# Score and value products of a fused eight-core decoder: the keys, not the queries, split by head parity

### What is the reference?

```
x = ln(x + L0_attn(x))        # stage A, product 0: self attention, 16 heads, causal
x = ln(x + L0_xattn(x, ctx))  # stage A, product 1: heads of x against heads of ctx, causal
x = ln(x + L0_ffn(x))         # stage M: 16 experts (weighted q, k, v, then out)
x = ln(x + L1_attn(x))        # stage B: causal, 4 key heads shared by 16 query heads
x = ln(x + L1_xattn(x, ctx))  # stages C (keys) and B (queries): linear attention, relu features
x = ln(x + L1_ffn(x))         # stage F: gated, low-rank experts

# each of the first, second and fourth:
scores = einsum('bhqd,bhkd->bhqk', q, k) / sqrt(16);  scores = where(k > q, -inf, scores)
out    = einsum('bhqk,bhkd->bhqd', softmax(scores), v)
```

### What was edited?

The queries are held once and the keys twice, side by side (even heads' rows kept, odd heads' rows kept), so that one product of 256 columns gives both heads of a group. The scores are no longer made pair by pair: four masks, then 8 products of 256 columns that go round the four row groups. The values are no longer summed in halves: 16 products go round the four column groups, after all four copies of the transposed probabilities. The split of the context keys for A sc1 becomes a step of GpSimd (`A cc`). The split of ScalarE's queries falls away; VectorE's key step of stage A has four operations in place of two, ScalarE's key step of stage B two in place of one. The order table loses the steps pvN.1, and the joined step stands after `rT`.

```diff
-A0 tt0.3@7 | A0 pv0.0@5 | C0 k@1 | A0 rT@2 | A0 pv0.1 | A1 sc0@6347 | A1 tt0.0@0 | A0 pj@2 | ...
+A0 tt0.3@7 | C0 k@1 | A0 rT@2 | A0 pv0@5 | A1 sc0@6347 | A1 tt0.0@0 | A0 pj@2 | ...
...
-A1 pv1.0@2 | A1 pv1.1 | A1 oT@0 | ...
+A1 pv1@2 | A1 oT@0 | ...
...
-B0 sc@3451 | ... | B0 tt.3@4 | M1 pT@6 | B0 pv.0@5 | B0 rT@0
-B0 pv.1 | M1 ao@7 | B0 pj@1 | ...
+B0 sc@3451 | ... | B0 tt.3@4 | M1 pT@6 | B0 rT@0
+B0 pv@5 | M1 ao@7 | B0 pj@1 | ...
 ORDER_POOL
-A0 xb | A0 vc | A1 xb | A1 vc | A0 n0 | C0 vm | A1 n0 | ...
+A0 xb | A0 vc | A1 xb | A1 vc | A0 cc | A0 n0 | A1 cc | C0 vm | A1 n0 | ...
 scores
-                    for pair in ((0, 1), (2, 3)):
-                        b = {}
-                        for g in pair:
-                            b[g] = opened(step, S.prob[k], g + 1, g)
-                            nc.tensor.matmul(b[g][:, :], ident_b[:, :], mask_b[:, :].unsqueeze(1).broadcast_to([P, 4, P]), start=True, stop=False,
-                                             skip_group_check=True)
-                        for c in range(KC):
-                            for par, q in enumerate((S.qe, S.qo)):
-                                for g in pair:
-                                    r = slice(32 * g, 32 * g + 32)
-                                    o = (2 * c + par) * P
-                                    last = c == KC - 1 and par == 1
-                                    mm = nc.tensor.matmul(b[g][:, o:o + P], q[r, c, :], kt(r, c), start=False, stop=last,
-                                                          tile_position=(32 * g, 0), skip_group_check=True)
+                    b = [opened(step, S.prob[k], g + 1, g) for g in range(G)]
+                    for g in range(G):
+                        nc.tensor.matmul(b[g][:, :], ident_b[:, :], mask_b[:, :].unsqueeze(1).broadcast_to([P, 4, P]), start=True, stop=False,
+                                         skip_group_check=True)
+                    for c in range(KC):
+                        for g in range(G):
+                            r = slice(32 * g, 32 * g + 32)
+                            mm = nc.tensor.matmul(b[g][:, 2 * c * P:2 * (c + 1) * P], S.q[r, c, :], kk(r, c), start=False, stop=c == KC - 1,
+                                                  tile_position=(32 * g, 0), skip_group_check=True)
 values_summed
-                    pe.wait_ge(S.probT_sb[k], nth(S.probT_sb[k], 2 * half + 2))
+                    pe.wait_ge(S.probT_sb[k], nth(S.probT_sb[k], G))
...
-                            for g in (2 * half, 2 * half + 1):
+                            for g in range(G):
 a_q (ScalarE)
-                    for m, (q, keep) in enumerate(((A.qe, even), (A.qo, odd))):
-                        for c in range(KC):
-                            a = nc.scalar.activation(q[:, c, :], bank("A q")[:, c * P:(c + 1) * P], ACT.Identity, bias=bq0_eo[:, m, c:c + 1], scale=keep)
+                    for c in range(KC):
+                        a = nc.scalar.activation(A.q[:, c, :], bank("A q")[:, c * P:(c + 1) * P], ACT.Identity, bias=bqk0[:, c:c + 1])
 "A qx" and "B qs" (ScalarE): one copy of 256 columns in place of two scaled ones; b_k (ScalarE): two scaled copies in place of one
 a_ctx_split (GpSimd, new)
+                    pool.wait_ge(A.score_ps[0], nth(A.score_ps[0], G))
+                    for par, keep in enumerate((even, odd)):
+                        v = nc.gpsimd.tensor_scalar(A.kk[:, :, par, :], C.of_turn[A.turn]["cxT"][:, :, :], keep, 1.0, ALU.mult, ALU.mult)
 a_k (VectorE)
-                        v = nc.vector.tensor_scalar(A.kT[:, c, :], bank("A k")[:, c * P:(c + 1) * P], bqk0[:, 2 + c:3 + c], None, ALU.add)
+                        for par, keep in enumerate((even, odd)):
+                            v = nc.vector.tensor_scalar(A.kk[:, c, par, :], bank("A k")[:, c * P:(c + 1) * P], bqk0[:, 2 + c:3 + c], keep, ALU.add, ALU.mult)
```

More of the change, by code:

```diff
@@ L86 @@
 A0 q@0 | A0 k@1 | A0 v@2 | A0 sc0@3456 | A0 tt0.0@7 | A1 q@0 | A0 tt0.1@1 | A1 k@2 | A0 tt0.2@3 | A1 v@4
-A0 tt0.3@7 | A0 pv0.0@5 | C0 k@1 | A0 rT@2 | A0 pv0.1 | A1 sc0@6347 | A1 tt0.0@0 | A0 pj@2 | C0 v@5 | A1 tt0.1@6
-A1 tt0.2@3 | C0 fk@0421 | A0 xT@5 | A1 tt0.3@6 | A1 pv0.0@7 | A1 rT@0 | A0 sc1@4521 | A0 tt1.0@3 | A0 tt1.1@6
-A1 pv0.1 | C0 kv@0 | A1 pj@4 | A0 tt1.2@5 | A0 tt1.3@3 | A0 pv1.0@2 | A0 pv1.1 | C1 k@7 | A1 xT@6 | A0 oT@1 | C1 v@0
+A0 tt0.3@7 | C0 k@1 | A0 rT@2 | A0 pv0@5 | A1 sc0@6347 | A1 tt0.0@0 | A0 pj@2 | C0 v@5 | A1 tt0.1@6
+A1 tt0.2@3 | C0 fk@0421 | A0 xT@5 | A1 tt0.3@6 | A1 rT@0 | A0 sc1@4521 | A0 tt1.0@3 | A0 tt1.1@6
+A1 pv0@7 | C0 kv@0 | A1 pj@4 | A0 tt1.2@5 | A0 tt1.3@3 | A0 pv1@2 | C1 k@7 | A1 xT@6 | A0 oT@1 | C1 v@0
 A1 sc1@4532 | A1 tt1.0@6 | M0 xT@1 | A1 tt1.1@7 | M0 lg@0 | C1 fk@4516 | A1 tt1.2@0 | A1 tt1.3@3 | M0 wT@7
-A1 pv1.0@2 | A1 pv1.1 | A1 oT@0 | C1 kv@3 | M0 e.0@7 | M0 e.1 | M1 xT@4 | M0 e.2 | M0 e.3 | M1 lg@5 | M0 e.4
+A1 pv1@2 | A1 oT@0 | C1 kv@3 | M0 e.0@7 | M0 e.1 | M1 xT@4 | M0 e.2 | M0 e.3 | M1 lg@5 | M0 e.4
 M0 e.5 | M1 wT@1 | M0 e.6 | M0 e.7 | M0 qkT@6 | M1 e.0@2 | M0 s@0 | M1 e.1 | M0 pT@3 | M1 e.2 | M0 ao@4 | M1 e.3
 M1 e.4 | M0 o.0@5 | M0 o.1 | M0 o.2 | M0 o.3 | M1 e.5 | B0 xT@1 | M1 e.6 | B0 q@7 | B0 v@6 | B0 k@0 | M1 e.7
-B0 sc@3451 | B0 tt.0@6 | B0 tt.1@7 | M1 qkT@0 | M1 s@2 | B0 tt.2@3 | B0 tt.3@4 | M1 pT@6 | B0 pv.0@5 | B0 rT@0
-B0 pv.1 | M1 ao@7 | B0 pj@1 | M1 o.0@2 | M1 o.1 | B0 xT4@3 | M1 o.2 | B0 q4@6 | M1 o.3 | B0 fq@4075 | B0 nd@13
+B0 sc@3451 | B0 tt.0@6 | B0 tt.1@7 | M1 qkT@0 | M1 s@2 | B0 tt.2@3 | B0 tt.3@4 | M1 pT@6 | B0 rT@0
+B0 pv@5 | M1 ao@7 | B0 pj@1 | M1 o.0@2 | M1 o.1 | B0 xT4@3 | M1 o.2 | B0 q4@6 | M1 o.3 | B0 fq@4075 | B0 nd@13
 B1 xT@6 | B1 q@2 | B1 v@4 | B1 k@0 | B0 pj4@7 | B1 sc@5613 | F0 xT@4 | B1 tt.0@2 | B1 tt.1@0 | F0 r@75 | B1 tt.2@6
-F0 b.0@4 | F0 b.1@2 | B1 tt.3@1 | B1 pv.0@7 | F0 rT@0 | B1 rT@3 | B1 pv.1 | F0 b.2@4 | B1 pj@6 | F0 l.0@1 | F0 l.1@2
+F0 b.0@4 | F0 b.1@2 | B1 tt.3@1 | F0 rT@0 | B1 rT@3 | B1 pv@7 | F0 b.2@4 | B1 pj@6 | F0 l.0@1 | F0 l.1@2
 F0 l.2@0 | B1 xT4@3 | F0 b.3@7 | F0 b.4@4 | B1 q4@5 | F0 d.0@61 | B1 fq@2035 | F0 d.1 | B1 nd@72 | F0 d.2 | F0 l.3@0
@@ L131 @@
 ORDER_POOL = """
-A0 xb | A0 vc | A1 xb | A1 vc | A0 n0 | C0 vm | A1 n0 | C1 vm | A0 n1 | M0 rn | A1 n1 | M1 rn | M0 n | B0 n3 | B0 xb
+A0 xb | A0 vc | A1 xb | A1 vc | A0 cc | A0 n0 | A1 cc | C0 vm | A1 n0 | C1 vm | A0 n1 | M0 rn | A1 n1 | M1 rn | M0 n | B0 n3 | B0 xb
 M1 n | B0 n4 | B1 n3 | B1 xb | F0 h.0 | F0 h.1 | F0 h.2 | F0 h.3 | B1 n4 | F0 h.4 | F0 h.5 | F1 h.0 | F1 h.1
@@ L173, in at @@
         self.x, self.stats, self.mv, self.ve, self.rstd = b("x"), b("stats"), b("mv"), b("ve"), b("rstd")
-        self.xT, self.qe, self.qo, self.kT = b("xT"), b("qe"), b("qo"), b("kT")
+        self.xT, self.q, self.kk, self.kT = b("xT"), b("q"), b("kk"), b("kT")
         self.probs, self.probsT, self.nmax, self.rsum, self.rep, self.repT, self.oT = (
@@ L237, in decoder @@
         neg_half = sb("neg_half", [P, 1])
-        bq0_eo = sb("bq0_eo", [P, 2, KC])
         simsq = sb("simsq", [P, KC, E0])
@@ L341, in decoder @@
             take = rooms["a"][t]
-            A.keep(t, probsT=take(G, BANK), probs=take(G, BANK), qe=take(KC, P), qo=take(KC, P), x=take(D), xT=take(KC, P), kT=take(KC, P),
+            A.keep(t, probsT=take(G, BANK), probs=take(G, BANK), q=take(KC, P), kk=take(KC, 2, P), x=take(D), xT=take(KC, P),
                    xin=take(D), cx=take(D), va=take(NH, HW), vc=take(NH, HW), nmax=take(NH), rsum=take(NH))
             a = A.of_turn[t]
-            A.keep(t, repT=a["qe"], oT=a["qo"], rep=a["x"])
+            A.keep(t, repT=a["q"], oT=a["xT"], rep=a["x"])
             take = rooms["b"][t]
-            B.keep(t, probs=take(G, BANK), qe=take(KC, P), qo=take(KC, P), x=take(D), xT=take(KC, P), nmax=take(NH), rsum=take(NH),
+            B.keep(t, probs=take(G, BANK), q=take(KC, P), kk=take(2, P), x=take(D), xT=take(KC, P), nmax=take(NH), rsum=take(NH),
                    va=sb(f"b{t}_va", [P, 4, 2, HW]), probsT=b_probsT)
@@ L350, in decoder @@
             rows = b["xT"].rearrange("p c n -> p (c n)")
-            B.keep(t, repT=b["qe"], oT=b["qo"], kT=b["xT"], rep=rows,
+            B.keep(t, repT=b["q"], oT=b["kk"], rep=rows,
                    fq=b["probs"][:, 2:4, :].rearrange("p b (j n) -> p (b j) n", j=2))
@@ L385, in decoder @@
         A.y_sb, A.ln_var, A.ln_rstd, A.x_sb = each(A, 2, y_sb=1, ln_var=1, ln_rstd=1, x_sb=1)
-        A.xb_sb, A.xT_ps, A.qx_sb, A.oc_sb, A.o_ps, A.rs_sb = counts(A, xb_sb=1, xT_ps=1, qx_sb=1, oc_sb=1, o_ps=1, rs_sb=1)
+        A.cc_sb, A.xb_sb, A.xT_ps, A.qx_sb, A.oc_sb, A.o_ps, A.rs_sb = counts(A, cc_sb=1, xb_sb=1, xT_ps=1, qx_sb=1, oc_sb=1, o_ps=1, rs_sb=1)
         M.route_ps, M.xT_sb, M.sq_sum, M.rn_sb, M.lg_sb = counts(M, route_ps=3, xT_sb=1, sq_sum=1, rn_sb=1, lg_sb=1)
@@ L575, in projected, with scores @@
                     mm.then_inc(done, 1)
-                def scores(S, step, k, kt):
-                    pe.wait_ge(const_sb, 3)
-                    for pair in ((0, 1), (2, 3)):
-                        b = {}
```

(97 more changed lines are left out.)

### What did one profiled run look like?

How to read it: one execution, slowest core, us unless ns; L and a number is a source line. 1 busy time by engine, 2 the same in 40 slices (tenths; PEclk the granted TensorE clock), 3 DMA queues, 4 the chain that set the end, 5 groups by cost and what they waited for, 6 DMA issues and landing times.

```text
span 211.0 us, 3479 instructions; the slowest of 8 cores (204.6 to 211.0 us)
## 1 busy us (share of the span) xinstructions
PE 190.1 (90%) x1324; PEld 143.5 (68%) x1324; DVE 104.0 (49%) x268; ACT 80.2 (38%) x235; POOL 31.1 (15%) x49
## 2 busy tenths in 40 slices
PE   7799999899693999979999998998979999999981
PEld 6768776786582556545677656786759896598840
DVE  0367385667763126123622217553778253664463
ACT  2349297925940000011000129403266544282520
POOL 3200325012100100000000000031010061401651
PEclk9999999999999699999999999999997999999997
DMA  5999999940008894070000000000000000000001
GB/s 131 272 333 301 350 329 305 326 148 0 0 16 184 248 327 139 5 196 3 0 3 0 0 2 0 3 0 0 5 0 0 3 0 0 3 0 0 3 2 50
DMA packets 6464, 19.44 MB, mean 92 GB/s; under 512 B 528, under 2 KB 3888, under 8 KB 5680
## 3 DMA queue, kind: packets, MB, share of 16 engines
q1 hardware_dynamic: 6160, 18.64, 28.7%
q10 hardware_dynamic: 288, 0.58, 1.1%
HBM read 18.94 MB, written 0.28 MB: 91 GB/s over the span
## 4 chain that ended last, share of the span: by engine, by line
PE 70%; ACT 11%; DVE 7%; DMA 6%; issue 3%; POOL 2%; SPq 0%; ACTq 0%; DVEq 0%; POOLq 0%
PE ps L721 18%; PE ps L754 7%; PE ps L567 7%; PE ps L614 5%; PE ps L574 5%; PE ps L906 5%; PE ps L603 4%; PE ps L917 4%; DMA attn_sb<-in_attn 3%; ACT ffn_sb L1012 3%; PE ps L933 2%; DMA attn_room<-gate_weights 2%; PE ps L593 2%; ACT b_room L1012 2%; PE ps L557 2%
## 5 line engine op out<-in xcount | busy, mean ns | idle before, releaser
L721 PE MATMUL ps<-moe_sb,m_room 128*128 128x384 f32 x64 | 23.1, 518 | 3.5 <-issue 3.5
L721 PE MATMUL ps<-moe_sb,attn_room 128*128 128x384 f32 x64 | 21.8, 488 | 1.0 <-DVE attn_room L1380 1.0
L721 PEld LDWEIGHTS ps<-moe_sb,m_room 128*128 128x128 f32 x64 | 12.6, 202 | 12.2 <-issue 5.6
L721 PEld LDWEIGHTS ps<-moe_sb,attn_room 128*128 128x128 f32 x64 | 11.7, 190 | 8.1 <-DVE attn_room L1380 1.2
L1380 DVE TENSOR_TENSOR m_room<-m_room 128x512 f32<-128x512 f32 x8 | 5.4, 690 | 14.8 <-PE ps L721 11.3
L1012 ACT ACTIVATE attn_room<-ps,attn_room 128x128 f32<-128x128 f32 x32 | 9.3, 426 | 5.3 <-DVE attn_room L1263 5.3
L1021 ACT ACTIVATE attn_room<-ps 128x512 f32<-128x512 f32 x16 | 10.2, 647 | 2.8 <-PE ps L603 2.8
L1012 ACT ACTIVATE ffn_sb<-ps,ffn_sb 128x128 f32<-128x128 f32 x32 | 9.2, 394 | 4.8 <-DVE ffn_sb L1263 4.8
L1380 DVE TENSOR_TENSOR attn_room<-attn_room 128x512 f32<-128x512 f32 x8 | 5.4, 690 | 11.1 <-DMA attn_room<-gate_weights 5.9
L1004 ACT ACTIVATE b_room<-ps 128x256 f32<-128x256 f32 (+1 forms) x4 | 1.4, 359 | 20.3 <-PE ps L557 20.2
L1172 POOL TENSOR_TENSOR b_rstd<-b_ve,neg_half 128x1 f32<-128x1 f32 x4 | 2.6, 644 | 44.6 <-DVE b_ve L1253 44.6
(11 more groups left out here) (358 smaller groups left out, 416.8 us busy)
## 6 DMA issues: line engine op xcount, KB each, us to landing
moe_sb<-in_moe_qkv SPq DMA_DIRECT2D x4, 1536.0 KB, 20.8
ffn_sb<-in_ffn SPq DMA_DIRECT2D x1, 3656.0 KB, 14.2
wmo<-in_moe_o SPq DMA_DIRECT2D x1, 2048.0 KB, 34.5
cross_sb<-in_cross SPq DMA_DIRECT2D x1, 1410.0 KB, 10.1
m_room<-gate_weights SPq DMA_DIRECT2D x4, 256.0 KB, 6.4
attn_room<-gate_weights SPq DMA_DIRECT2D x4, 256.0 KB, 5.4
attn_sb<-in_attn SPq DMA_DIRECT2D x1, 704.0 KB, 35.5
attn_sb<-in_attn SPq DMA_DIRECT2D x2, 256.0 KB, 6.8
```

The lines of the kernel that those rows point to most:

```text
L721: mm = nc.tensor.matmul(b[:, 0:3 * H0], M.wx[:, n % RING, j * P:(j + 1) * P], wmoe[:, g, c, j, :], start=(n == 0 and j == 0), stop=(n == 2 ...
```

### How long did it take before?

| | us |
|---|---|
| time, median of 3 runs (lowest to highest) | 211.97 (211.93 to 214.42) |
| span of the profiled execution, slowest core (7) | 211.0 |
| spans of the 8 cores | 204.6 to 211.0 |
| TensorE matmul busy | 190.1 (90%) |
| TensorE weight load busy | 143.5 (68%) |
| VectorE busy | 104.0 (49%) |
| ScalarE busy | 80.2 (38%) |
| GpSimd busy | 31.1 (15%) |
| share of TensorE in the chain that ended last | 70% |
| share of ScalarE, VectorE in that chain | 11%, 7% |

### What did the forecast say?

TensorE was taken to bound the kernel (on the path for 70% of the span): 10.4 us saved, less 3 and 0.8, gives 6.6, of which about 6 was expected. Predicted 206.0 us, range 202.5 to 210.0.

### What happened to the run time?

Change in run time: +4.0%.

The changed kernel takes 220.42 us (median of 4 runs, 219.47 to 221.15) against 211.95 us (211.5 to 214.42): ratio 1.040, 95% interval 1.032 to 1.048, slower where faster was forecast.

The account below looks back on a forecast made before the run.

Parts of the forecast that it names:

- The saving that the forecast rested on: Attention score and value steps: shorter products save 0.92 + 0.82 = 1.7 us a step, 10.4 us of TensorE time over six.
- TensorE bounds the attention stages, and the new products save 1.7 us a step: Attention stages: nearly all TensorE work on or next to the path; scores 2.28 to at most 1.36 us, values 1.90 to 1.08.
- The first maximum comes 0.5 us later at each of six steps, 3 us in all: Score steps: first maximum waits for four masks and all 8 products, about 0.86 + 1.3 us in place of 0.54 + 1.14.
- the sum that set this delay against the saving: Whole kernel: 10.4 - 3 - 0.8 = 6.6 us saved, of which about 6 us was expected.
- The strongest way to end slower: Attention stages: ScalarE's exponentials hold them; later first maximum (6 x 0.5 us) shows, value step wholly behind: 214.5 us; no separate chance.
- About 2 us of gain in stage B: Stage B: one third of the expected gain of about 6 us, with two thirds in stage A.
- What the last value step of stage A saves is lost while the gate weights travel: Between turned gate weights and first expert: TensorE idles or fills some 9 us, so that step's 0.8 us saving is lost.
- The splits on VectorE and GpSimd fall beside waits: Added splits on VectorE and GpSimd: they fall beside waits; no cost for them in the sum.

### Why was the prediction wrong?

The main cause: making the scores of all four banks in one round takes away the work that TensorE had behind the first two banks. It then waits about 2.0 us for the first maximum and exponentials at each score step of stage A, where it waited 0.4 us, and the TensorE clock, granted in full there before, falls to half for up to 15 us at a time. Joining the scores alone in the old kernel gave 219.07 us (ratio 1.039, 1.021 to 1.058), undoing only that in the changed kernel gave 210.19 us, and filling the waits with idle products gave a ratio of 1.005 (0.999 to 1.011). The saving that the forecast rested on did not reach the path either, even at full clock.

- **TensorE bounds the attention stages, and the new products save 1.7 us a step.** The sizes held or were on the careful side: the scores went from 2.28 to 1.11 us (1.36 had been allowed), the values from 1.90 to 1.08 us as forecast. That TensorE was busy there (96% up to the third score step) was also so. What failed is the step from this to a shorter path: the second halves of the scores and the first halves of the values were the work behind which waits for VectorE and ScalarE had been hidden (0.4 us were left of them), and the change took the cover as well as the cost. It holds for the values alone too. With the scores made pair by pair and the clock in full, joining the values shortened the way from the first score step to the last one of stage A by 0.11 us, where three value steps should have given 2.5: TensorE waited 0.8 to 0.9 us at each of them instead.
- **The first maximum comes 0.5 us later at each of six steps, 3 us in all.** The delay was right: from the first mask to the start of the first maximum it went from 1.7 to 2.1 us. What failed is the sum that set this delay against the saving as though the saving stayed. The round of scores ends 1.2 us earlier (2.1 us behind its first mask, not 3.3) and the first exponentials come 0.4 us later, and both go into one gap in which nothing else is ready: 0.4 us became 2.0. At full clock the three spans between score starts were 12.53, 10.86 and 14.25 us before and 12.93, 11.11 and 14.62 us after (each from a core at full clock): 1.0 us more in all. The stretch from the last of them to the first expert shows no clear gain (16.3 to 19.4 us on the eight cores before, 16.2 to 19.7 after), so stage A without the clock comes out level or about 1 us longer: the whole product saving was lost in the waits.
- **The step that was missing: the clock.** The sum took durations from rows at full clock. On one core TensorE was busy 78% over 27 us and 54% over the next 5 us, with idle stretches of 1.9 to 2.0 us behind three score steps, and the clock was then granted at 0.54 for 14.8 us. The span between the last two score starts of stage A went from 14.25 to 20.65 us; with idle products in the waits it was 14.6 us at full clock. Of the two clock levels, 2.4 and 1.2 GHz, this is the lower for nearly the whole stretch. The Trainium skill, "TensorE: Matmul & The Clock Gate", in its part on the HAM clock gate, says that the throttled state is the default and that activity releases it; under "A second HAM failure mode" it describes a kernel in which frequent short idles between groups of products make the clock swing. The trace agrees with the second: the engine was never idle for more than about 2 us in these stretches, yet the clock fell. It agrees with the first in that added products, with nothing else changed, had the clock granted in full in the same stretch.
- **The strongest way to end slower was a chain set by ScalarE, with only the later first maximum to show: 214.5 us.** (Six times 0.5 us on 212.0 is 215.0; the other half microsecond has no term.) Slower was named, but too mildly and without the clock. The first expert of the slowest core starts 11 us later (79.18 against 68.09 us, 1.75 us of it already there at the first masks), and the rest of the kernel gave 4 us back. On that core the first and third spans between score starts took 15.02 and 20.60 us, where cores of the same run at full clock took 12.93 and 14.62: 8.1 of the 11 us are the clock. The three spans at full clock are 1.0 us longer than before, so the chain effect that the rival named is there, in about that size.
- **About 2 us of gain in stage B.** From the first turn's scores to the second turn's took 27.6 us before and 27.75 to 28.5 us after; no gain there. From the second turn's scores to the end took 57.65 to 57.8 us before on the four cores whose clock did not dip in its first slices, and 57.7 us after on the one such core: no gain either. (The other cores took 59.3 to 60.9 us before and 58.2 to 59.4 after.)
- **What the last value step of stage A saves is lost while the gate weights travel.** Nothing speaks against it: that stretch did not get shorter, as said above.
- **The splits on VectorE and GpSimd fall beside waits.** That was right within the spread. VectorE's four key operations take 1.37 us in place of 0.61. With scores and values as before and only the key split and the wide products left, the kernel took 210.94 us (ratio 1.003, 0.998 to 1.008), so they cost nothing that can be measured. The changed kernel's wait of 0.9 us for the spread sums of the first turn is not theirs: it is absent with the key split and the values in halves.

The metric sharpens all of it: it is the slowest of 8 cores, and while before the granted clock was 1.00 on all eight cores from 15 to 55 us, afterwards every core had dips in stage A, at different places. The slowest core (mean clock 0.931) took 218.1 us and the fastest (0.958) 207.2 us; the mean clock alone does not rank them, as one of 0.927 took 212.5 us. How much of a saving would remain if TensorE had real work to put in the waits was not tried.

### What carries over to other kernels?

Before packing products more tightly, look at what the engine does in the microseconds behind them: where the next step needs a maximum and an exponential from other engines, the second half of the products may be the cover, as it was here, and a shorter product block then only lengthens the wait. Treat a saving on an engine with a clock that depends on activity as a saving only if the freed time is refilled; compare the granted clock and the busy digits by slice first, before any explanation by chains. A quick test is to put idle products in the new wait: if the granted clock and the time come back while the chain behind the products keeps its length (here 4.13 against 4.15 us from masks to transposes), it was the clock.

### What did the runs show of the hardware that was not expected?

- On one core TensorE had been busy 78% over 27 us and then 54% over 5 us, with waits of 2.0 us at most, when the clock was granted at 0.54 for 14.8 us. Before, with the same stretch 96% busy and waits of 0.4 us, it stayed at 1.00 on all eight cores from 15 to 55 us. Idle products of 2.05 us in each wait took the way from the first score step to the last of stage A from 42.5 to 39.5 us (37.7 before).
- Products of 32 rows and 256 columns cost the same as two of 128 columns when two row groups are in use (1.13 against 1.16 us for a pair of banks), and 16 records over four groups take the time of 8 over two (1.15 against 1.13 us). With 128 columns, 32 records over four groups fit in 1.17 us as well, so the width brought almost nothing; the number of row groups brought it all. The Trainium skill, "TensorEngine Tiling (Array Packing)", under "PSUM Bottleneck", warns that packing speeds up TensorE but not what empties PSUM; here that was the wait of 2.03 us for VectorE and ScalarE.
